# Routers with stationary weights, unread TensorE products, a later load of the count matrix and split transfers in a graph and mixture-of-experts network

**Trace summary.** How to read it: one execution, slowest core, us unless ns; L and a number is a source line. 1 busy time by engine, 2 the same in 40 slices (tenths; PEclk the granted TensorE clock), 3 DMA queues, 4 the chain that set the end, 5 groups by cost and what they waited for, 6 DMA issues and landing times. The chain is left out here.

```text
span 2839.9 us, 28581 instructions
## 1 busy us (share of the span) xinstructions
PE 2027.8 (71%) x8181; PEld 1081.5 (38%) x8181; DVE 1435.5 (51%) x3119; ACT 671.3 (24%) x2511; POOL 626.2 (22%) x603
## 2 busy tenths in 40 slices
PE   5642998375596664778779999998553795599453
PEld 4641445354342111233334444433442352354342
DVE  8880993312567887666435557554413315502621
ACT  4421000131115885222110332332121100200121
POOL 1776000203005773777300000000001000000011
PEclk9996999588798997899889999989677897799576
DMA  6360110462315774666420000000363000000253
GB/s 93 78 197 8 50 44 9 142 228 93 104 44 154 209 210 93 178 196 196 100 59 0 8 1 1 1 1 1 108 204 130 33 0 20 34 0 0 97 175 112
DMA packets 141926, 242.20 MB, mean 85 GB/s; under 512 B 50575, under 2 KB 68849, under 8 KB 141438
## 3 DMA queue, kind: packets, MB, share of 16 engines
q0 software_dynamic: 51104, 113.76, 14.6%
q1 hardware_dynamic: 80488, 112.05, 12.5%
q10 hardware_dynamic: 10230, 15.14, 1.7%
HBM read 191.36 MB, written 49.45 MB: 85 GB/s over the span
## 5 line engine op out<-in xcount | busy, mean ns | idle before, releaser
L896 POOL DMA_INDIRECT x_slots<-xn,pos_i x40 | 47.5, 1187 | 1476.0 <-DVE pos_i L1020 937.6
L1475 PE MATMUL bank<-pv,w 128*125 128x512 f32 x352 | 189.7, 654 | 42.0 <-DVE pv L1506 42.0
L1239 POOL DMA_INDIRECT kg<-k_rows,idx x176 | 171.1, 972 | 207.5 <-issue 204.5
L1801 DVE TENSOR_REDUCE mxp<-bank 125x1 f32<-125x500 f32 (+1 forms) x240 | 123.5, 582 | 161.7 <-PE bank L1683 161.7
L1239 POOL DMA_INDIRECT vg<-v_rows,idx x176 | 183.3, 1041 | 98.7 <-issue 89.9
L1294 PE MATMUL bank<-q,wT 125*128 125x512 bf16 x528 | 152.5, 405 | 71.8 <-DVE prod L1331 71.4
L133 POOL DMA_INDIRECT edge_table<-rec,pos_i x157 | 166.2, 1059 | 105.8 <-DVE pos_i L437 55.6
L1276 ACT ACTIVATE prod<-prod 128x64 f32<-128x64 f32 x704 | 171.1, 244 | 39.0 <-DVE prod L1331 38.3
L1890 PE MATMUL bank<-A,xn 125*128 125x500 f32 (+1 forms) x480 | 168.3, 512 | 1.8 <-PEq L544 1.8
L1780 ACT ACTIVATE pT<-bank 125x500 f32<-125x500 f32 (+1 forms) x240 | 107.2, 521 | 208.2 <-PE bank L1696 208.2
L1925 DVE TENSOR_TENSOR tmp<-bank,bs 125x512 f32<-125x512 f32 x20 | 13.8, 691 | 280.0 <-PE bank L1900 280.0
(11 more groups left out here) (437 smaller groups left out, 3585.2 us busy)
## 6 DMA issues: line engine op xcount, KB each, us to landing
xs<-x_slots SPq DMA_DIRECT2D x32, 512.0 KB, 8.3
y_slots<-xs SPq DMA_DIRECT2D x51, 256.0 KB, 5.1
row<-edge_keys SPq DMA_DIRECT2D x20, 512.0 KB, 4.9
x_slots<-blank SPq DMA_DIRECT2D x14, 512.0 KB, 7.8
b2b<-in_L_ffn_b_dram SPq DMA_DIRECT2D x3, 2048.0 KB, 10.3
count_matrix<-A SPq DMA_DIRECT2D x10, 610.4 KB
A<-count_matrix SPq DMA_DIRECT2D x10, 610.4 KB
w1s<-in_L_ffn_W_dram SPq DMA_DIRECT2D x8, 512.0 KB, 10.1
```

Of the source, the lines that this page charges most:

```text
L1239: nc.gpsimd.indirect_dma_start(out=into[:, h * G + g, :], out_offset=None, in_=source, in_offset=bass.IndirectOffsetOnAxis(ap=index[:, h * ...
L1475: nc.tensor.matmul(y, w[:, h], pv[:, h], start=False, stop=False, skip_group_check=True).then_inc(used[h], 1)
L1801: nc.vector.tensor_reduce(mxp[:, h, t, j:j + 1], bank[0:P, bank_of("s", m, t, j, h), 0:cn], X, ALU.max).then_inc(reduced, 1)
```

**Starting point.**

| what | value |
|---|---|
| time, median of 3 runs | 2840.29 us (2838.86 to 2845.7) |
| time of the profiled execution, its span | 2841.67 us, 2839.9 us |
| TensorE busy, weight loads | 2027.8 us (71%), 1081.5 us (38%) |
| VectorE, ScalarE, GpSimd busy | 1435.5, 671.3, 626.2 us |
| mean granted clock of TensorE, of full speed | 0.869 |
| DMA | 242.20 MB, mean 85 GB/s |

**Reference program.**

```python
x = x + _L0_gnn_ref(_layernorm(x), edge_index, ...)
x = x + _L0_ffn_ref(_layernorm(x)[None], ...)[0]          # mixture, two experts a row
x = x + _L1_gnn_ref(_layernorm(x), edge_index, edge_attr_8, ...)
x = x + _L1_ffn_ref(_layernorm(x)[None], ...)[0]          # attention, then a mixture, one expert a row
x = x + _L2_gnn_ref(_layernorm(x), src, dst, ...)         # mean over neighbours
x = x + _L2_ffn_ref(_layernorm(x)[None], ...)[0]          # wavelet
x = x + _L3_gnn_ref(_layernorm(x), edge_index, ...)       # mean over neighbours
x = x + _L3_ffn_ref(_layernorm(x)[None], ...)[0]          # mixture, one expert a row

# a mixture with one expert a row, inside _L1_ffn_ref
x = _layernorm(x + sa, g1, beta1)
t = x.reshape(-1, D)
logits = t @ Wg + bg
idx = jnp.argmax(logits, axis=-1)
h = gelu(jnp.einsum('td,edh->teh', t, W1) + b1)
y = jnp.einsum('teh,ehd->ted', h, W2) + b2
moe = jnp.einsum('ted,te->td', y, jax.nn.one_hot(idx, E))
return _layernorm(x + moe, g2, beta2)

# the mean over neighbours, inside _L2_gnn_ref
neigh = segment_sum(feature[src], dst, n)
degs = segment_sum(ones, dst, n)
hk = concatenate([feature, neigh / maximum(degs, 1)[:, None]]) @ W + b
return relu(hk)
```

**Patch.** The router takes its weights as the stationary operand and the transposed tile as the moving one; ScalarE copies the 8 x 125 logits out and adds the bias, and TensorE transposes them back. `keep_busy` is a product of which nothing is read; it is put into the norms, into the router and between the scatters and the expert loop. The count matrix is loaded in the norm after the mixture, two tiles to a pair of transfers (112 and 13 partitions); the stores of the output are split in the same way. Each gathered tile has a semaphore of its own, so that each is added when it lands.

```diff
@@ -530,6 +530,10 @@
                         last.then_inc(tile_kept, 1)
 
 
+        def keep_busy(pe, cols):
+
+            nc.tensor.matmul(bank[:, 7, 0:cols], ones[:], iota[:, 0:cols], start=True, stop=True)
+
         def norm(src, dst, scale=None, shift=None, turn=True, relu=False, add_to=None, also=None):
 
 
@@ -594,6 +598,9 @@
                 if turn:
                     @block.tensor
                     def _(pe):
+                        for t in range(T // 2):
+                            pe.wait_ge(counted, 2 * t + 1)
+                            keep_busy(pe, 512)
                         for t in range(T):
                             pe.wait_ge(done, t + 1)
                             if t >= 2:
@@ -601,6 +608,7 @@
                             for k in range(K):
                                 last = nc.tensor.transpose(bank[:, t % 2, k * P:(k + 1) * P], dst[:, t, k * 128:(k + 1) * 128], ident[0:P, 0:P])
                             last.then_inc(turned, 1)
+                            keep_busy(pe, 128)
 
         def turn_rows(src, also):
 
@@ -669,7 +677,8 @@
             std = sb("std", [P, 3, T], F32, c)
             gb = sb("gb", [P, 2, D], F32, c)
             wr = sb("wr", [128, K, NX], F32, c)
-            br = sb("br", [P, NX], F32, c)
+            br = sb("br", [NX, 1], F32, c)
+            lgT = sb("lgT", [NX, N], F32, c)
             lg = sb("lg", [P, T, NX], F32, c)
             p = sb("p", [P, T, NX], F32, c)
             q = sb("q", [P, T, NX], F32, c)
@@ -678,6 +687,7 @@
             counted, merged, var_made, std_made, rstd_made = (sem(n) for n in ("counted", "merged", "var_made", "std_made", "rstd_made"))
             scaled, normed, turned, kept, affine_ld = (sem(n) for n in ("scaled", "normed", "turned", "kept", "affine_loaded"))
             ld, made, step, lg_shifted, exped = (sem(n) for n in ("router_loaded", "logits_made", "step", "logits_shifted", "exped"))
+            lgT_made, lgT_kept = sem("turned_logits_made"), sem("turned_logits_kept")
             with nc.Block() as block:
                 @block.sync
                 def _(sp):
@@ -686,35 +696,63 @@
                         sp.dma_start(gb[:, 1], spread(a[shift])).then_inc(affine_ld, 16)
                     sp.dma_start(wr[:], a[w].rearrange("(k p) n -> p k n", p=128)).then_inc(ld, 16)
                     if bias is not None:
-                        sp.dma_start(br[:], spread(a[bias])).then_inc(ld, 16)
+                        sp.dma_start(br[:], a[bias].rearrange("(e o) -> e o", o=1), allow_slow_non_contiguous=True).then_inc(ld, 16)
                     loads(sp)
 
                 @block.tensor
                 def _(pe):
                     def logits(t):
                         pe.wait_ge(kept, t + 1)
+                        if t >= 2:
+                            pe.wait_ge(lgT_kept, t - 1)
                         for k in range(K):
-                            last = nc.tensor.matmul(bank[0:P, 2, t * NX:(t + 1) * NX], xT[:, k, t * P:(t + 1) * P], wr[:, k, :], start=(k == 0), stop=(k == K - 1))
-                        return last
-
+                            last = nc.tensor.matmul(bank[0:NX, 2 + t % 2, 0:P], wr[:, k, :], xT[:, k, t * P:(t + 1) * P], start=(k == 0), stop=(k == K - 1))
+                        last.then_inc(lgT_made, 1)
+
+                    def turn_back(t):
+                        pe.wait_ge(lgT_kept, t + 1)
+                        return nc.tensor.transpose(bank[0:P, 4, t * NX:(t + 1) * NX], lgT[:, t * P:(t + 1) * P], ident[0:NX, 0:NX])
+
+                    for t in range(T // 2):
+                        pe.wait_ge(counted, 2 * t + 1)
+                        keep_busy(pe, 512)
+                    if scale is not None:
+                        for t in range(0, T, 2):
+                            pe.wait_ge(scaled, t + 1)
+                            keep_busy(pe, 512)
+                    pe.wait_ge(ld, 16 if bias is None else 32)
                     for t in range(T):
                         pe.wait_ge(normed, t + 1)
                         for k in range(K):
                             last = nc.tensor.transpose(bank[:, t % 2, k * P:(k + 1) * P], dst[:, t, k * 128:(k + 1) * 128], ident[0:P, 0:P])
                         last.then_inc(turned, 1)
-                        if t == 1:
-                            pe.wait_ge(ld, 16 if bias is None else 32)
                         if t >= 1:
                             logits(t - 1)
-                    logits(T - 1).then_inc(made, 1)
+                        else:
+                            keep_busy(pe, 128)
+                        if t >= 2:
+                            turn_back(t - 2)
+                    logits(T - 1)
+                    turn_back(T - 2)
+                    turn_back(T - 1).then_inc(made, 1)
 
                 @block.scalar
                 def _(act):
                     act.wait_ge(var_made, 1)
                     nc.scalar.activation(std[:, 1], std[:, 0], ACT.Sqrt).then_inc(std_made, 1)
-                    for t in range(T):
-                        act.wait_ge(turned, t + 1)
-                        nc.scalar.copy(xT[:, :, t * P:(t + 1) * P], bank[:, t % 2, 0:K * P].rearrange("p (k n) -> p k n", k=K)).then_inc(kept, 1)
+                    if bias is not None:
+                        act.wait_ge(ld, 32)
+                    for t in range(T + 1):
+                        if t < T:
+                            act.wait_ge(turned, t + 1)
+                            nc.scalar.copy(xT[:, :, t * P:(t + 1) * P], bank[:, t % 2, 0:K * P].rearrange("p (k n) -> p k n", k=K)).then_inc(kept, 1)
+                        if t >= 1:
+                            act.wait_ge(lgT_made, t)
+                            u = bank[0:NX, 2 + (t - 1) % 2, 0:P]
+                            if bias is None:
+                                nc.scalar.copy(lgT[:, (t - 1) * P:t * P], u).then_inc(lgT_kept, 1)
+                            else:
+                                nc.scalar.activation(lgT[:, (t - 1) * P:t * P], u, ACT.Identity, bias=br[:]).then_inc(lgT_kept, 1)
                     if mode == "two" or pmax is not None:
                         act.wait_ge(lg_shifted, 1)
                         nc.scalar.activation(p[:], q[:], ACT.Exp).then_inc(exped, 1)
@@ -760,13 +798,8 @@
                             dve.wait_ge(scaled, t + 1)
                             nc.vector.scalar_tensor_tensor(dst[:, t], dst[:, t], std[:, 2, t:t + 1], gb[:, 1], ALU.mult, ALU.add).then_inc(normed, 1)
 
-                    dve.wait_ge(ld, 16 if bias is None else 32)
                     dve.wait_ge(made, 1)
-                    raw = bank[0:P, 2, 0:T * NX].rearrange("p (t e) -> p t e", t=T)
-                    if bias is None:
-                        chain(nc.vector.tensor_copy(lg[:], raw))
-                    else:
-                        chain(nc.vector.tensor_tensor(lg[:], raw, br[:].unsqueeze(1).to_broadcast([P, T, NX]), ALU.add))
+                    chain(nc.vector.tensor_copy(lg[:], bank[0:P, 4, 0:T * NX].rearrange("p (t e) -> p t e", t=T)))
                     if mode == "one" and pmax is None:
                         first_best(gate[:], lg[:], 0)
                         return
@@ -793,8 +826,9 @@
         moe_w_ld = [dma_sem(f"expert_weights_loaded{b}") for b in range(WB)]
         moe_b_ld = dma_sem("expert_biases_loaded")
         moe_layers = iter(range(3))
-
-        def mixture(src, rows, router, router_bias, mode, w1, b1, w2, b2, gate, picks, func, acc, pmax=None, final=False, scale=None, shift=None, later=None):
+        fetched = [[dma_sem("row_fetched") for t in range(T)] for s in range(2)]
+
+        def mixture(src, rows, router, router_bias, mode, w1, b1, w2, b2, gate, picks, func, acc, pmax=None, final=False, scale=None, shift=None):
 
             layer = next(moe_layers)
             F2 = FF // 128
@@ -817,9 +851,9 @@
 
             run(norm_and_route, src, rows, router, router_bias, gate, mode, pmax, picks, scale, shift, loads)
             chosen = [picks[:, 0], picks[:, 1]] if mode == "two" else [gate[:]]
-            run(experts, layer, (w1s, w2s, b1r, b2b), load_weights, gate, chosen, func, rows, acc, pmax, final, later)
-
-        def experts(layer, weights, load_weights, gate, picks, func, rows, acc, pmax, final, later):
+            run(experts, layer, (w1s, w2s, b1r, b2b), load_weights, gate, chosen, func, rows, acc, pmax, final)
+
+        def experts(layer, weights, load_weights, gate, picks, func, rows, acc, pmax, final):
 
             w1s, w2s, b1r, b2b = weights
             top = len(picks)
@@ -855,9 +889,7 @@
                 last_tile = sb("last_tile", [P, 2, NX], F32, c)
             else:
                 from_i = None
-            rows_put = dma_sem("rows_put")
-            fetched = [[dma_sem("fetched") for half in range(2)] for s in range(top)]
-            halves = (range(0, T // 2), range(T // 2, T))
+            rows_put, issued = dma_sem("rows_put"), sem("scatter_issued")
 
```

(51 more changed lines are left out.)

**Forecast.** All touched places were taken to lie on the path, TensorE at clock 0.50 bounding the last router (24.66 of 26 us); 21 + 10 + 8 + 20 + 7 + 9 - 3 = 72 us gave 2768 us, range 2745 to 2795.

**Outcome.** The kernel now needs 2.6% less time.

The changed kernel takes 2766.66 us (median of 4 runs, 2764.04 to 2771.08), and the kernel before took 2839.57 us beside it (median of 4 runs); the ratio to the kernel before is 0.974, with a 95% interval of 0.9727 to 0.9753. The profiled execution has a span of 2764.1 us, and the mean granted clock is 0.905 of full speed (0.869 before).

The account below looks back on a forecast made before the run.

Parts of the forecast that it names:

- Routers: Three routers: 125 columns moving and unread products ahead bring the full clock; about 25 us becomes about 18, 21 in all.
- Count matrix: Mixture that loads the count matrix: weights come late behind that load; moving it to the norm gives 20 us back.
- The norm behind it: Norm after the mixture that loaded the count matrix: it and the next norm should hide the load; no loss allowed.
- First expert tiles: First tile of three expert loops: first product, second product and transposes, now cold, gain 3.5 us each, 10 in all.
- Sums behind the gathers: End of three mixtures: adding each tile as it lands leaves one sum instead of five; 2.5 us each, 7 in all.
- Output stores: End of kernel: stores end 16.6 us after the last sum; split over more engines and begun earlier they return 9 us.
- The four norms with transposes: Four norms: the same halving by the clock gains perhaps 2 us each, 8 in all.
- The steps between the scatters: Semaphore steps between scatters: a cost of about 3 us.

**Why the prediction of 2768 us was right, and which of its steps missed.**

The kernel became 73 us faster (2839.57 to 2766.66), and 72 had been forecast. The main cause is not one thing but three of nearly equal size: the count matrix taken out of an expert loop (22.6 us of that loop's 76.0), TensorE at its full clock in the three routers (21.3 of 107.2 us), and gathers and output stores that end sooner (11.8 and 10.0 us). Undoing one edit at a time brought back a part of each: 17.1 us of the loop with the load in it again, 9.4 us of the routers with the old operands, and 10.8 us of gathers and end with whole stores. Unread products ahead of cold stretches are worth some 16 us of the whole, part of it in the routers' 21.3.

That the sum came within 1 us is partly luck. Terms that promised too much (first expert tiles 4.4 us, norms 2.0, the norm that hides the load 2.0) cancel terms that promised too little (sums behind the gathers 4.8, the load 2.6, scatters 1.4, stores 1.0).

**Routers: right.** The step was that 8 moving columns keep the clock at half speed, and that 125 would bring it to full. The three routers lost 21.3 us, 21 had been allowed. With the new router but no unread products in it, the clock of the last router was 0.50 in its first 4.2 us and 1.00 from 2634 us on, and the three routers took only 5.7 us more. With the old router behind unread products the clock was 1.00 for 4.7 us and then 0.51, although TensorE was busy for 16.00 of those next 16 us, and the three routers took 9.4 us more. So it is the swap that keeps these routers at the full clock, and the unread products only bring it up earlier; against the 107.2 us before, the swap alone gave 15.6 us, the unread products alone 11.9, both together 21.3. The swap changes both operands at once, so the stationary one (125 columns before, 8 after) could be the reason as well; but transposes of the kernel before, with 128 stationary and 125 moving columns, ran at 1.00 (the last section has the windows), so a wide stationary operand alone did not keep the clock down. The new form isn't cheaper in itself: at the full clock the old one took 1.25 us a tile (2631.02 to 2632.27), the new one takes 1.73.

**Count matrix: right in size, and nearly so in cause.** The step was that weights come late behind this load, for 20 us; 22.6 came back. With the load put back into the loop, but split into transfers of 112 and 13 partitions, the loop took 70.55 us, so 17.1 us are due to its place; the other 5.5 are put down to the whole transfers of 125 partitions, which were not tried alone. What the prediction had not seen is that most of the wait in the trace of before is not TensorE waiting for weights (4.6 us) but ScalarE being held for 6.34 and 7.90 us while it issued loads of weights, with the activations behind them. That is only the form of the wait: with the load in the loop and the weights issued by SyncE, ScalarE was free, SyncE was held for 10.22 us, TensorE waited 10.84 us for weights, the loop still took 67.08 us, and the ratio stayed at 0.978. Which queue issues the weights only decides which engine is seen to wait. They landed late in both runs: 16.5 to 23.8 us after their issue (medians), against 4.8 and 6.0 us with the load out of the loop, at a DMA share of 1.0. Full DMA engines are not the whole reason, though: in the kernel before, with transfers of 125 partitions, the share was only 0.56 and 0.54 during the two issues that held ScalarE (windows of before), and loads of the second weights still landed 30.4 us after their issue. What held them there is not shown.

```profile
2106.00:2116.00 10.00, 5.04 (x19) 2.46 (x18) 0.52 (x1) 1.10 (x3) 0.00 (x0) 0.83 0.56 183
2116.00:2126.00 10.00, 3.48 (x19) 2.47 (x19) 0.50 (x2) 1.10 (x3) 0.00 (x0) 0.79 0.54 175
```

**The norm behind it: missed.** It should have hidden the load; it took 28.7 us instead of 26.7, as its scale and shift landed late beside the matrix (a wait of 1.88 us; 0.27 with the load back in the loop). The mean after it didn't wait for the matrix.

**First expert tiles: the mechanism was right, the term mis-sized.** 3.5 us had been allowed for each of three, 10 in all; they gained 2.4, 0.6 and 2.6, or 5.6 us. The prediction counted the second product and the transposes of the first tile as cold as its first product. In the trace of before the second product already took 1.95 us, against 1.88 in later tiles; only the first product (3.78) and two sets of transposes (1.11 and 1.06, against 0.60) were cold (timeline of before, last mixture):

```profile
2735.20 1.06 PE L915 MATMUL bank<-ident,xT 128*128 128x128 f32 x4
...
2736.06 1.95 PE L942 MATMUL bank<-w2s,xT 128*128 128x512 f32 x4
...
2739.63 0.60 PE L915 MATMUL bank<-ident,xT 128*128 128x128 f32 x4
```

In the second mixture the clock, full under the unread products, fell again within the first tile (windows of the changed kernel; the granted clock is third from the end):

```profile
2045.00:2048.80 3.80, 3.80 (x9) 1.44 (x8) 0.00 (x0) 0.00 (x0) 0.00 (x0) 1.00 0.48 175
2049.80:2057.00 7.20, 6.43 (x29) 4.96 (x30) 0.43 (x1) 4.48 (x6) 0.00 (x0) 0.76 1.05 392
```

In the five other profiled kernels that keep these unread products the same tile took 6.2 to 6.4 us instead of 7.9; one of them, with whole stores, changes nothing in this mixture. So the fall doesn't follow from the change, and its cause stays open. Over those five the three tiles gained 6.0 to 7.3 us in all, still well under 10.

**Sums behind the gathers: too small.** 7 us had been allowed, one sum for five in each mixture; the mixtures gained 3.7, 2.1 and 6.0. The first two are near the 2.5 us each that were forecast. The last is more, for a reason that stood in another term: its gathers run beside the output stores. With the stores whole again, 125 partitions each, and everything else as changed, the stretch from the last add to the last sum took 31.98 us (31.68 before the change, 25.73 after it): there the early sums alone gained nothing, and the split of the stores gave it all.

**Output stores: right.** 9 us had been allowed for the end behind the last sum, and it went from 16.6 to 6.6. With whole stores it was 11.2, so the split gives 4.5 us there and the earlier sums are left with the other 5.5. The reason for the split is in the DMA share: 0.32 of 16 engines, about 5, while the stores of before ran alone behind the last sum; beside the gathers it was 0.51 with whole stores and 0.85 with split ones. The Trainium skill (DMA: Bandwidth & Descriptors, Why a DMA increments its semaphore by 16 and not by 1) states that a transfer is spread over the largest number of engines, up to 16, that divides the slowest dimension of both its sides; as an estimate from that page 125 rows get 5 engines, 112 get 16 and 13 get 13. By that rule, the trace agrees: 0.32 is 5 of 16.

**Small terms.** The four norms with transposes gained 6.0 us against 8, of which the 1.1 us of the first were lost again before the first result behind it. The steps between the scatters cost 1.6 against 3.

**What stays open.** The place and the form of the load were told apart only inside the loop; whole transfers in the norm weren't tried. The early sums were never undone alone; what they give at the end is what the split leaves over.

**What to carry to other kernels.**

Read the granted clock of a stretch beside TensorE's busy time: the routers here were busy throughout and still at 0.50, and swapping the operands, so that the wide side moves, paid before anything had to be pruned. Look for work that loads little for a bulk load to run beside: here the move cost the norm 2.0 us and gave the loop 17.1 or more. And price a transfer by the DMA share while it runs alone: here a share near a third was worth cutting the partitions differently, and the gathers beside it gained 6.3 us too.

**What the runs showed of the hardware that was not expected.**

- The issue of a transfer can hold its engine: loads of weights that took 0.53 us to issue took up to 7.92 us on ScalarE's queue and 10.22 us on SyncE's while the count matrix was in flight, in the kernel before at a DMA share of only 0.54 to 0.56 (7.90 us).
- Transposes alone bring the clock up. In a norm of the kernel before, where TensorE did nothing but transposes of 125 columns after 51.79 us of idleness, the granted clock went from 0.50 to 1.00 (windows of before):

```profile
731.50:735.00 3.50, 3.50 (x16) 2.91 (x16) 3.50 (x9) 1.73 (x3) 0.00 (x0) 0.50 1.03 279
735.00:737.00 2.00, 1.68 (x11) 1.23 (x10) 0.52 (x2) 1.38 (x4) 0.00 (x0) 0.75 0.96 320
737.00:740.00 3.00, 2.12 (x16) 1.56 (x16) 0.00 (x0) 2.36 (x5) 0.00 (x0) 1.00 0.33 124
```

  The Trainium skill (TensorE: Matmul & The Clock Gate, Part 4: PE-mode transpose) states that the full clock doesn't engage for TensorE's transpose mode. Here the trace differs, for float32 transposes, and the measurement decides: this norm, part of which already ran at the full clock, gained 1.1 us.
- The same transposes, with products of 8 moving columns between them, left the clock at 0.50 for a whole router of 24.6 us.
